# Full blocks of one expert's rows multiplied inside the second edge pass of a two-layer graph network

**Profile.** How to read it: one execution, slowest core, us unless ns; L and a number is a source line. 1 busy time by engine, 2 the same in 40 slices (tenths; PEclk the granted TensorE clock), 3 DMA queues, 4 the chain that set the end, 5 groups by cost and what they waited for, 6 DMA issues and landing times. The chain is left out here.

```text
span 4399.6 us, 60597 instructions
## 1 busy us (share of the span) xinstructions
PE 3381.6 (77%) x14922; PEld 2538.2 (58%) x14923; DVE 2382.9 (54%) x8134; ACT 1823.6 (41%) x4575; POOL 2699.5 (61%) x2858
## 2 busy tenths in 40 slices
PE   0876676676665778777777867948699999999998
PEld 0444444444444455555555546846477777777777
DVE  5434444444443555565656542234477777777776
ACT  2244444444443444444444411112255555555554
POOL 5037777777776777777777730030476667666663
PEclk9967877878787888888889878978799999999999
DMA  4133333333334344444434325441233333333331
GB/s 106 61 121 111 111 111 111 111 111 111 111 111 139 115 123 120 122 123 120 123 119 124 119 78 199 152 128 63 80 109 101 101 101 101 100 101 101 100 102 54
DMA packets 220972, 484.55 MB, mean 110 GB/s; under 512 B 56629, under 2 KB 118004, under 8 KB 220550
## 3 DMA queue, kind: packets, MB, share of 16 engines
q0 software_dynamic: 139296, 386.65, 30.4%
q1 hardware_dynamic: 81382, 94.59, 6.7%
HBM read 416.70 MB, written 64.34 MB: 109 GB/s over the span
## 5 line engine op out<-in xcount | busy, mean ns | idle before, releaser
L1657 POOL DMA_INDIRECT rows<-table,src_idx x880 | 845.2, 960 | 392.5 <-issue 218.5
L720 POOL DMA_INDIRECT rows<-table,src_idx x880 | 836.2, 950 | 268.1 <-issue 266.0
L945 POOL DMA_INDIRECT rows<-table,src_idx x880 | 835.7, 950 | 267.9 <-issue 250.1
L814 DVE TENSOR_TENSOR AR<-AR,ps 128x256 f32 x880 | 370.5, 421 | 592.8 <-PE ps L771 530.0
L1070 DVE TENSOR_TENSOR AR<-AR,ps 128x256 f32 x880 | 370.1, 421 | 347.1 <-PE ps L1004 269.9
L1750 PE MATMUL ps<-rows,AR 128*128 128x256 f32 x1760 | 539.2, 392 | 9.0 <-issue 6.3
L1004 PE MATMUL ps<-rows,work 128*128 128x256 f32 x1168 | 382.8, 453 | 108.0 <-DMA rows<-table,src_idx 90.2
L1866 DVE TENSOR_TENSOR AR<-AR,ps 128x256 f32 x880 | 369.3, 420 | 175.9 <-PE ps L1750 100.2
L771 PE MATMUL ps<-rows,work 128*128 128x256 f32 x880 | 318.1, 489 | 169.4 <-DMA rows<-table,src_idx 151.0
L1004 PEld LDWEIGHTS ps<-rows,work 128*128 128x128 f32 x1168 | 243.4, 227 | 205.0 <-issue 122.4
L771 PEld LDWEIGHTS ps<-rows,work 128*128 128x128 f32 x880 | 187.3, 238 | 272.4 <-issue 143.1
(11 more groups left out here) (485 smaller groups left out, 6713.5 us busy)
## 6 DMA issues: line engine op xcount, KB each, us to landing
rows<-table,src_idx POOLq DMA_INDIRECT x2640, 2.8
AR<-h_sorted SPq DMA_DIRECT2D x56, 512.0 KB, 3.6
table<-AR SPq DMA_DIRECT2D x147, 128.0 KB, 1.7
AR<-in_L_ffn_Wd SPq DMA_DIRECT2D x8, 1024.0 KB, 12.5
y_sorted<-work SPq DMA_DIRECT2D x56, 128.0 KB, 1.7
XN<-in_x SPq DMA_DIRECT2D x4, 1536.0 KB, 16.0
AR<-in_x SPq DMA_DIRECT2D x4, 1536.0 KB
out_x<-XN SPq DMA_DIRECT2D x48, 128.0 KB
```

Source lines behind the costliest of these rows:

```text
L720: g.indirect_dma_start(out=rows[:, u * D:(u + 1) * D], out_offset=None, in_=table[0], in_offset=bass.IndirectOffsetOnAxis(ap=src_idx[:, x: ...
L814: v.tensor_tensor(acc, acc, pair(y), ALU.add).then_inc(s_av, 1)
L945: g.indirect_dma_start(out=rows[:, u * D:(u + 1) * D], out_offset=None, in_=table[1], in_offset=bass.IndirectOffsetOnAxis(ap=src_idx[:, x: ...
L1657: g.indirect_dma_start(out=rows[:, u * D:(u + 1) * D], out_offset=None, in_=table[2], in_offset=bass.IndirectOffsetOnAxis(ap=src_idx[:, x: ...
```

**Starting point.**

- median of 3 runs: 4404.0 us (4395.91 to 4404.72)
- the profiled execution's own time: 4401.34 us
- its span: 4399.6 us, granted clock 0.874 on average
- busy share of the span: PE 77%, DVE 54%, ACT 41%, POOL 61%
- second edge pass, first to last gather: 1403.4 to 2563.4 us
- block loop, first transposes to last: 2667.4 to 2907.4 us

**Computes.**

```python
x = x + gnn(xn, edge_index) + mix(xn)            # two graph convolutions, two edge passes
x = x + ffn(layernorm(x))

def ffn(xf):                                     # W1 256x1024, Wg 1024x8, Wd 8 x 1024x256
    H = gelu(xf @ W1 + b1)
    probs = softmax(H @ Wg + bg)
    assign = argmax(probs)
    out[r] = probs[r, assign[r]] * (H[r] @ Wd[assign[r]] + bd[assign[r]])
```

**Patch.** 40 of the 56 blocks (NB1 = T - 9) move into the turns of the pass; 16 (NB2) are left to the loop.

- In each turn i from 11 on, DVE **picks** a block (`pick`, eight small steps at q 5 to 8): the expert with the most rows that are placed and not yet taken (`cnt - dq`), and 128 of them. SP, in its turn i = k+12, reads the row and the expert from the pick, waits for the scatters that wrote these rows, and loads the 128 rows (512 KB), the expert's weights (1 MB, two buffers `XW`) and its bias. In turn i = k+13 PE transposes the block (q 1 and 2, into `ps[3]` and `ps[4]`, ahead of tile f's own product, which now waits for ACT's copies of it at q 4), and multiplies it at q 9, 10, 11 and 14 into `ps[6]`; DVE adds the bias at q 17, and SP stores.
- `ps[6]` is taken from the visits: four banks, not five.
- PE and ACT run one turn more, to 52.
- The experts' weights are no longer loaded at the start. Experts 0 to 5 are loaded by SP in turns 49 to 51, where the accumulators are done, 6 and 7 behind the last block of the pass, into the two buffers. The zero rows and the eight zero scatters move from the block behind the pass to its end.
- The table is built for 16 blocks in the same block as the loop, whose turns are written out. `pos_all` now holds the place in the region; the place in `y_sorted` is found by comparing each row's 128-row piece with the list of all blocks (`v_pos`, three DVE operations on 128 x 392 elements, 7 times, beside the loop).

```diff
+NB1 = T - 9
+NB2 = BLK - NB1
...
-        banks = [0, 1, 2, 5, 6]
+        banks = [0, 1, 2, 5]
...
             def _(sp):
...
+                for i in range(T + 4):
+                    k = i - 12
+                    if has_block(k):
+                        sp.wait_ge(s_pk, NPICK * (k + 1))
+                        at = sp.value_load(xoff[0:1, k:k + 1], min_val=0, max_val=JUNK - P)
+                        e = sp.value_load(xexp[0:1, k:k + 1], min_val=0, max_val=NE - 1)
+                        for b in range(3):
+                            sp.wait_ge(s_sc[b], 16 * ((i - 5 - b) // 3 + 1))
+                        sp.wait_ge(*xt8.room(k))
+                        sp.dma_start(XH, h_sorted[bass.ds(at, P), :]).then_inc(s_xh, 16)
+                        sp.wait_ge(xmm.sem, k)
+                        sp.dma_start(XW[k % 2].rearrange("p (k n) -> p k n", n=D),
+                                     A["L0_ffn_Wd"][bass.ds(e, 1)].rearrange("e (k p) n -> p (e k) n", p=P)).then_inc(s_xw[k % 2], 16)
...
+                    if has_block(k - 1):
+                        sp.wait_ge(*xyb.after(k - 1))
+                        sp.dma_start(y_sorted[(k - 1) * P:k * P, :], xy).then_inc(s_xy, 16)
+                    if i == T:
+                        sp.wait_ge(s_ns, NS * (T - 1) + 1)
+                        experts(0, 2)
...
+                sp.wait_ge(*xmm.after(NB1 - 1))
+                experts(WDN, NE)
...
                 def side(i, q):
-                    f = i - 2
+                    f, k = i - 2, i - 13
+                    if q == 4 and has_block(k):
+                        a.wait_ge(*xt8.after(k))
+                        a.wait_ge(*xmm.room(k))
+                        a.copy(XHT[:, 0:512], ps[3][:, :])
+                        a.copy(XHT[:, 512:1024], ps[4][:, :]).then_inc(xcp.sem, 1)
...
                 def side(i, q):
-                    f = i - 2
+                    f, b = i - 2, i - 13
+                    if q in (1, 2) and has_block(b):
+                        if q == 1:
+                            pe.wait_ge(s_xh, 16 * (b + 1))
+                            if has(f - 1):
+                                pe.wait_ge(*fht.after(f - 1))
+                        for k in range(4 * (q - 1), 4 * q):
+                            ins = pe.transpose(ps[3 + k // 4][:, k % 4 * P:(k % 4 + 1) * P], XH[:, k * P:(k + 1) * P], ident[:, :])
...
+                    if q in (9, 10, 11, 14) and has_block(b):
+                        p = (9, 10, 11, 14).index(q)
+                        if p == 0:
+                            pe.wait_ge(s_xw[b % 2], 32 * (b // 2 + 1))
+                            pe.wait_ge(*xcp.after(b))
+                            pe.wait_ge(*xyb.room(b))
+                        for k in range(2 * p, 2 * p + 2):
+                            ins = pe.matmul(ps[6][:, 0:D], XHT[:, k * P:(k + 1) * P], XW[b % 2][:, k * D:(k + 1) * D],
+                                            start=k == 0, stop=k == HC - 1)
...
                             pe.wait_ge(*fht.room(f))
+                            if has_block(b):
+                                pe.wait_ge(*xcp.after(b))
...
+                    if n == 0:
+                        v.tensor_tensor(av8, cnt, dq, ALU.subtract).then_inc(s_pk, 1)
+                    if n == 1:
+                        v.tensor_reduce(avm, av8, AX.X, ALU.max).then_inc(s_pk, 1)
...
+                    if 5 <= q <= 8 and has_block(i - 11):
+                        for n in range(2 * (q - 5), 2 * (q - 4)):
+                            pick(i - 11, n)
+                    if q == 17 and has_block(b):
+                        v.wait_ge(*xmm.after(b))
+                        v.wait_ge(s_xw[b % 2], 32 * (b // 2 + 1))
+                        v.wait_ge(s_xy, 16 * b)
+                        v.tensor_tensor(xy, ps[6][:, 0:D], xbd[b % 2], ALU.add).then_inc(xyb.sem, 1)
```

More of the change, by code:

```diff
@@ L911, in build @@
         NS = NORM + 3
+        NPICK = 8
+        xt8, xcp, xmm, xyb = (Step(sem("x_" + n), 1) for n in "t8 cp mm yb".split())
+        s_pk, s_xh, s_xy, s_ti, s_zr, s_z = (sem("x_" + n) for n in "pick rows y_out tail_i zero_row zeros".split())
+        s_xw = [sem(f"x_wd{b}") for b in range(2)]
+        s_tz = sem("x_tail_zero")
         with nc.Block() as block:
@@ L921, in _, with experts @@
                 sp.wait_ge(s_w, 5 * 16)
-                for e in range(NE // 2):
-                    sp.dma_start(WD[:, expert(e) * HC * D:(expert(e) + 1) * HC * D].rearrange("p (k n) -> p k n", n=D),
-                                 A["L0_ffn_Wd"][e].rearrange("(k p) n -> p k n", p=P)).then_inc(s_wd, 16)
+                def experts(first, last):
+                    for e in range(first, last):
+                        sp.dma_start(wd_of(e).rearrange("p (k n) -> p k n", n=D),
+                                     A["L0_ffn_Wd"][e].rearrange("(k p) n -> p k n", p=P)).then_inc(s_wd, 16)
@@ L988, in _ @@
                 one_hot(1)
-                turns(0, T + 3, side, visit)
+                start(a, xcp)
+                turns(0, T + 4, side, visit)
             @block.tensor
             def _(pe):
-                start(pe, ftp, ffm, ft8, flg, fpf)
+                start(pe, ftp, ffm, ft8, flg, fpf, xt8, xmm)
                 pe.wait_ge(s_k, 8)
@@ L1045, in side @@
                             ins.then_inc(flg.sem, 1)
-                turns(0, T + 3, side, visit)
+                turns(0, T + 4, side, visit)
             @block.vector
             def _(v):
-                start(v, srow, fxt, fhb, fsl, fps)
+                start(v, srow, fxt, fhb, fsl, fps, xyb)
                 link = Chain(v, s_kc)
@@ L1172, in build @@
+        nbase, npos = (rows[:, 3 * HID + 5 * P + 64 * q:3 * HID + 5 * P + 64 * q + T] for q in range(2))
+        eqb = [AR[:, HR0 + NE * D + 1024 * q:HR0 + NE * D + 1024 * q + 7 * BLK] for q in range(2)]
+        hL = [AR[:, 12544 + b * HID:12544 + (b + 1) * HID] for b in range(3)] + [rows[:, HID:2 * HID]]
+        bT = [(rows[:, 2 * HID:3 * HID], work[:, 0:HID])[b] for b in range(2)]
+        yb = [small[:, b * D:(b + 1) * D] for b in range(2)]
         with nc.Block() as block:
-            s_v, s_a, s_ti, s_z, s_zt, s_bt, s_bp = (sem("g_" + n) for n in "v a ti z zt bt bp".split())
+            s_v, s_a, s_bp, s_bt, s_bd = (sem("e_" + n) for n in "v a bp table bd".split())
@@ L1196, in _ @@
+                for b in range(2):
+                    sp.wait_ge(s_ys[b], 16 * ((NB2 + 1 - b) // 2))
             @block.scalar
             def _(a):
+                start(a, c2)
                 a.wait_ge(s_a, 1)
                 a.activation(gate, gate, ACT.Exp).then_inc(s_a, 1)
+                for t in range(NB2):
+                    b = t % 2
+                    a.wait_ge(*t8.after(t))
+                    a.wait_ge(*ex.room(t))
+                    a.copy(bT[b][:, 512:1024], ps[2 * b + 1][:, :]).then_inc(c2.sem, 1)
@@ new lines, in _ @@
+                for t in range(NB2):
+                    pe.wait_ge(s_hl[t % 4], 16 * (t // 4 + 1))
+                    pe.wait_ge(*c1.room(t))
+                    pe.wait_ge(*c2.room(t))
+                    for k in range(HC):
+                        ins = pe.transpose(ps[2 * (t % 2) + k // 4][:, k % 4 * P:(k % 4 + 1) * P], hL[t % 4][:, k * P:(k + 1) * P], ident[:, :])
+                    ins.then_inc(t8.sem, 1)
+                    if t > 0:
+                        p_ex(t - 1)
+                p_ex(NB2 - 1)
```

273 lines of the change are left out of this document (150 added, 123 removed).

**Outcome.** The changed kernel takes **4221.2 us** (median of 4 runs, 4216.5 to 4229.7) beside 4404.4 us before (4 runs). A later series of five runs gave 4217.1 beside 4396.3, ratio 0.9589 (0.9576 to 0.9602).

The account below looks back on a forecast made before the run. POOL was taken to bound the second edge pass and PE the block loop. From 4401.3 us, -173.2 for removed blocks, +16 for missed turns and +1 for tail and hand-over gave 4245 us, range 4218 to 4300.

Parts of the forecast that it names:

- What bounds what: Second edge pass: POOL sets the pace at 24.2 us a turn; block loop: PE bound, 4.33 us a block.
- the signs named as right: Gathers end 2565 to 2585, POOL's waits below 40 us, clock above 0.90, loop 95 to 115 us after last gather.
- the signs named as wrong: POOL waits above 60 us, gathers end after 2600, PE waits for weights or block rows, loop blocks over 4.5 us apart.
- The removed blocks: Block loop: 40 of 56 blocks leave at 4.33 us each, -173.2 us; the remaining 16 keep that pace.
- +16 us for turns that PE misses: Pass: PE needs 24.0 of POOL's 24.2 us; single turns miss, 0.45 us over 35 turns; bounds 0 and +115.
- Net, the wait goes from 2.31 to 1.8: Pass turn: block products cover 2.6 us of PE's wait for Gelu, the picks delay Gelu 2.1 us.
- delay Gelu in full: Pass turn: eight DVE pick steps of 0.26 us ahead of Gelu's bias add delay Gelu by 2.1 us.
- The tail: After the last gather: +2.5 us for three turns, +7.5; last scatter at 2630.7 instead of 2623.16.
- The end of the pass and the hand-over: Zero scatters and POOL's drain end at 2657.3, hand-over takes 11 us; with the tail, loop start +1 us, bounds -10 and +15.
- One more turn for block 39 and the last expert loads: End of the pass: these fit beside the zero scatters' landing and POOL's drain, which ends at 2657.3.
- Late rows: Rival, pass: weights delay gathered rows' landing from 2.8 to 9.5 us; +294 us, 4523 us; chance 0.05.
- the picks: Rival, pass: DVE's picks slow POOL by 2.1 us in each of 35 turns; +74 us, 4319 us; chance 0.04.

Follow-up runs that it names:

- the first tail version: Changed kernel with loads of experts 2 and 3 moved behind the last block's loads, and SP doing POOL's end-of-pass waits: 4220.3 us, ratio 0.9589 to before.

**Why the prediction was right, and where its sums were off.**

**What bounds what** was right: POOL in the pass, PE in the loop, and blocks move from the one to the other. All the signs named as right came: gathers ending at 2567 (2565 to 2585 were named; 2560.8 the second time), POOL's waits for PE 17.1 us (below 40), a clock of 0.92 (above 0.90), the loop 97.9 us behind the last gather (95 to 115), blocks 4.33 us apart. One of the signs named as wrong came too, though behind the pass and for block 39 alone: PE waited 2.71 us for its rows and 11.55 for its weights and bias.

**The removed blocks**, -173.2 us, measured -175.5 with the ends of the stage, and 87.6 us between 36 and 16 blocks. The seven `v_pos` steps are hidden beside the loop, as costed.

**+16 us for turns that PE misses**, measured between -1 and +3, is the mis-sized term, the larger part of the 24 us. Its two halves fared differently. The work was nearly right: 18.9 us of PE at a clock of 0.93 were to cost 20.3 us a turn; the trace has 653.87 / 31 = 21.1, at 0.94. The waits were not: 3.7 us were left for them in 24.0, and 36.0 / 31 = 1.2 is there. Most of that excess stood in the turn that the sum began with: 14.6 us of work at a clock of 0.85 are 17.2, which leaves 3.9 of the 21.07 for waits; the trace from 1750 on has 590.09 / 31 = 19.0 us of busy time a turn and 79.0 / 31 = 2.5 of such waits. "Net, the wait goes from 2.31 to 1.8": the wait for Gelu went to 0.4 us in 31 turns. The cover holds (without it the wait is 1.7 us a turn), but the claim that the picks "delay Gelu in full" is not borne out: twelve more of their steps lengthened the wait by 1.3. The timelines show it directly: from the end of the products with W1 to the start of Gelu it was 4.0 us before, 5.4 and 4.9 in the two profiles of the change, and 6.7 with the picks three times (means of 31 turns from 1750 on), so eight steps delay Gelu by 0.9 to 1.4 us and not by 2.1. And PE's wait for ACT's copies, taken as 1.0, does not appear among the waits of L1111 in this stretch; 0.5 us a turn for DVE's copy of the tile (16.2 us) stands there. So PE needs 22.3 us a turn and not 24.0, and with a margin of 1.9 us, and POOL up to 16 rows ahead, no turn falls behind far enough to stop POOL.

**The tail**, +7.5 us, did not come: from the last gather to the last scatter it was 59.8 us before and is 57.8 and 58.5. The +1.5 a turn ahead of the products with W1 was there: they begin 3.2, 2.5 and 2.5 us into three turns, 1.9, 1.2 and 1.2 before. Their own clock did not rise (5.69, 6.66 and 5.37 us, as against 5.49, 6.69 and 5.18). What gave it back were the products with Wg at the end of each turn: 1.95 us at a granted clock of 1.00, where they took 3.36 to 3.58 at 0.50 to 0.54. They now come behind the block's products. With twenty blocks, where the tail has none, they took 3.58 us again, and from the last gather to the last scatter it was 60.5 us. That PE's work can matter here the doubled products show: +11.5 us to the last scatter.

**The end of the pass and the hand-over**: from the last scatter to the hand-over 26.6 us were forecast and 28.8 measured, then 11 and 11.3. The step "One more turn for block 39 and the last expert loads (issued about 2643, 16.1 us) fit beside" was half right: the block's chain and POOL's drain came to an end together, 2 us later than the drain was to. With the tail's 7.5 too many, the stretch from the last gather to the loop was forecast at 105 and is 98.

**Late rows and the picks**, the other rivals: both fell, by the profile of the change (gathers still take 0.95 us to issue and land 3.0 us after it, 2.8 before) and by their experiments. The rule of the Trainium skill (SBUF — State Buffer, SBUF: two separate sides), by which VectorE in some modes keeps GpSimd from writing descriptors, would have added DVE's extra time to POOL's pace if these steps ran in such a mode; with 74 us more of these 128x8 steps in the thousand the gathers took 951 ns, so no run here shows it for operations of this kind.

One slip in the text changes nothing: when turn i picks, tiles 0 to i-4 are placed and i-11 blocks taken, so eight tiles are waiting, not nine. That is 1024 rows over 8 experts, at least 128 in one: a full block is there, with nothing to spare, which is also why no turn earlier could be used.

**What to carry to other kernels.**

Work moved from a stage where an engine is the bound to one where it waits saves its price in the first; what it costs in the second is found by adding up, for a turn, the engine's busy time and only those waits that its own input does not cause. Waits do not add up: a later Gelu or an extra wait first eats the engine's waits for rows, so sum a turn as a whole, and take what a higher clock gives back from rows of a similar busy share. Doubling and tripling the moved work finds the margin directly. At a hand-over where several loads and a drain end within a few us of each other, putting one of them in front only lets the next be last.

**What was not expected of the hardware.**

- More work made the old work shorter: from 1750 to 2500 the granted clock was 0.85 before, 0.94 with the change and 0.99 with two sets of products, and PE's busy time in this stretch rose by 64 us for 134 us of added work.
- SP needed 12.74 us merely to issue four loads of 1 MB and 15.44 for six, with the DMA engines full (the profile gives shares of 1.02 and 1.06 for these stretches); one load took 0.40 us at a share of 0.66 (at 2615.58 in the first tail version). Everything behind them on SP waits that long, a small store included. Why SP is held no run here shows.
- POOL's drain took 7.65 us where it began after its scatters had landed, and 17.3 or 21.8 us where it began before, while POOL was still issuing them; in both cases it ended within some 8 us of the landing.
